# A transformer stack on one core: late normalisation, out-bias, zone weights and router steps moved

## The diff under test

1. Attention 1: the last chunk's NBIAS, normalisation, transposition and copy go from the first tile steps of filling step -2 to later ones (normalised at m = 11 of step -2 into a buffer of its own in AR, turned and copied at m = 1 of step -1). The output bias is added by GpSimd inside the first f0's loop for six chunks, and for the last two after the first keys and queries are stacked. The zeroing of MM0 waits for the first key stack.
2. The f0 loop's hooks for the next stage's normalisation stand at other tiles.
3. The router's chain on VectorE is cut into halves at separate tiles.
4. The zones' raw weights are loaded to other addresses in another order, three at the start of f0's loop, two when the routing weights are used up, three when f0's last products and splits are done; two zones are rounded before f0's last copy, two low halves taken before its end.
5. Preparation for attention 2 is reordered: the output-side products come before the last chunk's transposition and go to bank 6, the bias product goes after the second zone product, GpSimd's early part goes to attention 1, its late part behind the first selection; one of two runs of 12 fillers is gone.

```diff
+        HIGHS = (0, 6, 7, 1, 2, 3, 4, 5)
+        POOL_LO = (6, 2, 7)
+        DVE_LO = (0, 1, 3, 4, 5)
+        LOADS = (0, 1, 2, 6, 7, 3, 4, 5)
...
+        def normed_rows(n, c):
+            return LASTN if to_attention(n) and c == NC - 1 else XN[:, c % 2]
...
@@ f0_dve
-                    if ahead(n) and m == 9 and not first:
+                    if ahead(n) and m == 10 and not first:
                         next_bias(c - 1)
...
             if to_zones(n):
                 next_low(NC - 2)
+                split_low(v, n + 1, DVE_LO[0], ST[n + 1].z_lo2)
             back(NC - 1)
@@ f0_pool
-                    if ahead(n) and m == 8 and c > 0:
+                    if ahead(n) and m == 7 and c > 0:
                         next_power(g, n, c - 1, TPC)
+                    if to_attention(n) and m == 11 and c > 1:
+                        add_out_bias(g, n + 1, c - 2)
...
+            if to_zones(n):
+                split_low(g, n + 1, POOL_LO[0], ST[n + 1].z_lo)
@@ f0_act
-                    if ahead(n) and 10 <= m < 10 + TPC and not first:
-                        next_normed(c - 1, m - 10)
+                    if ahead(n) and m > 10 and not first:
+                        next_normed(c - 1, m - 11)
+                    if ahead(n) and m == MT0 - 1 and not first:
+                        next_normed(c - 1, TPC - 1)
...
+            if to_zones(n):
+                act.wait_ge(S.u_pe, D.u_pe + tiles0)
+                for e in HIGHS[0:2]:
+                    split_high(n + 1, e)
             acc_copy(NC - 1)
@@ a0_pool
+        def add_out_bias(g, n, c):
+            g.wait_ge(N.xn, normed_before(n - 1) + c + 1)
+            xs = X[:, c * TPC:(c + 1) * TPC, :]
+            g.tensor_tensor(xs, xs, T.bo.unsqueeze(1).to_broadcast([P, TPC, H]), ALU.add).then_inc(ST[n].xb, 1)
...
-            sem, count = x_done(n)
-            g.wait_ge(sem, count)
+            g.wait_ge(S.ks, 1)
             g.memset(MM0, 0.0).then_inc(S.zero, 1)
-            for c in range(NC):
-                g.wait_ge(N.xn, normed_before(n - 1) + c + 1)
-                xs = X[:, c * TPC:(c + 1) * TPC, :]
-                g.tensor_tensor(xs, xs, T.bo.unsqueeze(1).to_broadcast([P, TPC, H]), ALU.add).then_inc(S.xb, 1)
+            g.wait_ge(S.qs, 2)
+            for c in (NC - 2, NC - 1):
+                add_out_bias(g, n, c)
+            prep_pool_early(stages.index("a1"))
@@ a0_pe
-                    if m == 4 and i == -2:
+                    if m == 1 and i == -1:
                         FRONT["pe"].next_turn(NC - 1)
@@ a0_act
-                    if m == 0 and i == -2:
+                    if m == 11 and i == -2:
                         for t in range(TPC):
                             FRONT["act"].next_normed(NC - 1, t)
-                    if m == 7 and i == -2:
+                    if m == 1 and i == -1:
                         FRONT["act"].next_copy(NC - 1)
@@ a0_dve
-                    if m == 0 and i == -2:
+                    if m == 8 and i == -2:
                         FRONT["dve"].next_bias(NC - 1)
@@ f1_sp
-            for e in range(E1):
...
+            for i, e in enumerate(LOADS):
+                z_in = zone_sems(n)[i % 4]
+                if i >= 4:
+                    sp.wait_ge(z_in, 32)
+                if e == 6:
+                    sp.wait_ge(F.w_pe, B.w_pe + 2 * NC)
+                if e == 3:
+                    sp.wait_ge(F.gated, B.gated + tiles0)
                 if e == 5:
-                    sp.wait_ge(F.back, B.back + NC)
+                    sp.wait_ge(F.h_lo, B.h_lo + tiles0)
+                sp.dma_start(raw_zone(e)[:, 0, :], a.zone_up[e]).then_inc(z_in, 16)
+                sp.dma_start(raw_zone(e)[:, 1, :], a.zone_down[e]).then_inc(z_in, 16)
+            if n == PREP_IN:
+                sp.wait_ge(F.down, B.down + tiles0)
+                prep_sp_out(n + 1)
@@ prep_act
+            act.wait_ge(ST[n - 1].z_lo, len(POOL_LO))
+            act.wait_ge(ST[n - 1].z_lo2, 2)
@@ f1_pe
                 if n == PREP_IN:
                     prep_pe_heads(n + 1)
+                    prep_pe_out(n + 1)
                 FRONT["pe"].next_turn(NC - 1)
-                keep_busy(pe, bank(0), 12)
-                if n == PREP_IN:
-                    pe.wait_ge(N.xt, turned_before(n))
-                    prep_pe_out(n + 1)
-                    pe.wait_ge(ST[n + 1].prep_copy, 4)
-                    pe.wait_ge(ST[n + 1].prep_lo, 1)
                 keep_busy(pe, bank(0), 12)
...
                 up(z)
+                if n == PREP_IN and z == 1:
+                    prep_pe_bias(n + 1)
+                    pe.wait_ge(ST[n + 1].prep_lo, 1)
@@ f1_act
-                split_high(n, 0)
+                for e in HIGHS[2:]:
+                    split_high(n, e)
                 for t in range(TPC):
                     FRONT["act"].next_normed(NC - 1, t)
-                split_high(n, 1)
-                FRONT["act"].next_copy(NC - 1)
-                for e in range(2, E1):
-                    split_high(n, e)
                 if n == PREP_IN:
                     prep_act(n + 1)
+                FRONT["act"].next_copy(NC - 1)
@@ f1_dve
+                split_low(v, n, DVE_LO[1], S.z_lo2)
                 FRONT["dve"].next_bias(NC - 1)
-                split_low(v, n, DVE_LO[0], S.z_lo2)
-                FRONT["dve"].next_low(NC - 1)
-                for e in DVE_LO[1:]:
+                for e in DVE_LO[2:]:
                     split_low(v, n, e, S.z_lo2)
-                residual()
                 if n == PREP_IN:
                     prep_dve(n + 1)
+                FRONT["dve"].next_low(NC - 1)
+                residual()
@@ f1_pool
-                if n == PREP_IN:
-                    prep_pool_late(n + 1)
...
             for b in range(NB):
                 select(b, early(n) and b > 2)
+                if n == PREP_IN and b == 0:
+                    prep_pool_late(n + 1)
```

More of the change, by code:

```diff
@@ L275, in to_zones, with to_attention @@
             return ahead(n) and stages[n + 1] == "f1"
+        def to_attention(n):
+            return ahead(n) and stages[n + 1] == "a0"
+        def normed_rows(n, c):
+            return LASTN if to_attention(n) and c == NC - 1 else XN[:, c % 2]
         PREP_IN = stages.index("a1") - 1
@@ L280, in program @@
         ROUTE_A1 = names(dict(bank=bank(0), ready=FIRST, smax=NH1 * NB, tokens=0, tanh=0, hidden=2, logits=2, exp=3, softmax=3,
-                              picks=(3, 4, 5), weights=6, spread=7, known=7))
+                              picks=((3, 3), (4, 4), (5, 5)), weights=(6, 6), spread=7, known=7))
         R0 = 6 * MT0
         ROUTE_F0 = names(dict(bank=bank(5), ready=FIRST // 2, smax=0, tokens=R0 + 5, tanh=R0 + 6, hidden=R0 + 7, logits=R0 + 8,
-                              exp=R0 + 9, softmax=R0 + 10, picks=(R0 + 11, R0 + 12, R0 + 13), weights=R0 + MT0,
-                              spread=R0 + MT0 + 2, known=R0 + MT0 + 4))
+                              exp=R0 + 10, softmax=R0 + 10, picks=((R0 + 11, R0 + 12), (R0 + 13, R0 + 14), (R0 + 15, R0 + 16)),
+                              weights=(R0 + 18, R0 + 19), spread=R0 + 20, known=R0 + 22))
         XTC = XT[:, 0:1024].rearrange("p (u n) -> p u n", u=2)
@@ L302, in program @@
         ACC = ar(o + 768, 512)
+        LASTN = ar(6144, 512).rearrange("p (t h) -> p t h", t=TPC)
         HH = [RR[:, 0:512], RR[:, 512:1024], H3[:, 0:512]]
@@ L569, in next_normed @@
                 k = c * TPC + t
-                ins = act.activation(XN[:, c % 2, t, :], X[:, k, :], ACT.Identity, scale=RSTD[:, k:k + 1], bias=NBIAS[:, k:k + 1])
+                ins = act.activation(normed_rows(n, c)[:, t, :], X[:, k, :], ACT.Identity, scale=RSTD[:, k:k + 1],
+                                     bias=NBIAS[:, k:k + 1])
                 if t == TPC - 1:
@@ L680, in next_turn @@
                 for t in range(TPC):
-                    last = pe.transpose(bank(7)[:, t * P:(t + 1) * P], XN[:, c % 2, t, :], ident)
+                    last = pe.transpose(bank(7)[:, t * P:(t + 1) * P], normed_rows(n, c)[:, t, :], ident)
                 last.then_inc(N.tr, 1)
@@ L927, in step @@
                         rounded(i + 2, 1)
+                    if m == 11 and i == -2:
+                        for t in range(TPC):
+                            FRONT["act"].next_normed(NC - 1, t)
                     if m == 10 and now:
@@ L1461, in prep_pe_out, with prep_pe_bias @@
             for h in range(NH1):
-                pe.matmul(bank(7)[0:1, 0:H], R.buv[:, h:h + 1], R.wo[:, h * H:(h + 1) * H], start=(h == 0), stop=False)
-            pe.matmul(bank(7)[0:1, 0:H], ones[0:1, 0:1], T.bo1[0:1, :], start=False, stop=True).then_inc(S.prep_pe, 1)
+                pe.matmul(bank(6)[0:1, 2 * H:3 * H], R.buv[:, h:h + 1], R.wo[:, h * H:(h + 1) * H], start=(h == 0), stop=False)
+            pe.matmul(bank(6)[0:1, 2 * H:3 * H], ones[0:1, 0:1], T.bo1[0:1, :], start=False, stop=True).then_inc(S.prep_pe, 1)
+        def prep_pe_bias(n):
+            S = ST[n]
```

(73 more changed lines are left out.)

12 lines of the change are left out of this document (2 added, 10 removed).

## The computation

```python
x = x + 0.5 * ffn0(LN(x))    # f0: 8 experts, top 2, plus a shared expert; silu(gate) * up, then down
x = x + attn0(LN(x))         # a0: 16 heads of 8, 4 key/value heads; softmax(q k / SCALE); output bias bo
x = x + 0.5 * ffn0(LN(x))    # f0 again
x = x + 0.5 * ffn1(LN(x))    # f1: below
x = x + attn1(LN(x))         # a1: latent attention, 8 heads
x = x + 0.5 * ffn1(LN(x))    # f1 again

def ffn1(x):                                  # 8 "zones", each sequence goes to 3 of them
    h = tanh(x.mean(axis=1) @ W1 + b1)
    top_p, top_i = top_k(softmax(h @ W2 + b2), 3)
    w = one_hot(top_i, 8) weighted by top_p / top_p.sum()
    return x + sum(w[:, e] * (gelu(x @ Wa[e]) @ Wb[e]) for e in range(8))
```

## Baseline

| what | us |
|---|---|
| time, median of 3 runs | 1515.67 (1513.77 to 1516.41) |
| the profiled execution | 1514.86 |
| its span | 1513.1 |
| TensorE busy | 1439.8 (95%) |
| VectorE busy | 1120.1 (74%) |
| ScalarE busy | 975.6 (64%) |
| GpSimd busy | 595.6 (39%) |

### Its profile

How to read it: one execution, slowest core, us unless ns; L and a number is a source line. 1 busy time by engine, 2 the same in 40 slices (tenths; PEclk the granted TensorE clock), 3 DMA queues, 4 the chain that set the end, 5 groups by cost and what they waited for, 6 DMA issues and landing times.

```text
span 1513.1 us, 27605 instructions
## 1 busy us (share of the span) xinstructions
PE 1439.8 (95%) x9752; PEld 1158.4 (77%) x9752; DVE 1120.1 (74%) x2433; ACT 975.6 (64%) x1759; POOL 595.6 (39%) x580
## 2 busy tenths in 40 slices
PE   6999999979999999999999988999979999989998
PEld 6888887765666665688888766989967777769998
DVE  3776777688888888476777786687768888866765
ACT  6456555547777777755665645777736666667886
POOL 4466666630000000025666555667710111136664
PEclk9999999999999999999999998999999999999999
DMA  6000000000000000010000002000000000000001
GB/s 177 1 1 1 1 1 1 1 0 1 1 1 1 1 1 1 2 72 1 1 1 1 1 0 98 1 1 2 1 1 1 2 2 1 2 2 1 16 15 29
DMA packets 13321, 16.88 MB, mean 11 GB/s; under 512 B 768, under 2 KB 10496, under 8 KB 12928
## 3 DMA queue, kind: packets, MB, share of 16 engines
q1 hardware_dynamic: 13184, 15.11, 3.3%
HBM read 13.01 MB, written 2.10 MB: 10 GB/s over the span
## 4 chain that ended last, share of the span: by engine, by line
PE 77%; DVE 10%; ACT 5%; issue 4%; POOL 3%; DMA 1%; SPq 0%; DVEq 0%; POOLq 0%; ACTq 0%
PE PS L623 16%; PE PS L1732 8%; PE PS L651 8%; PE PS L1749 8%; PE PS L772 5%; PE PS L792 5%; PE PS L780 4%; PE PS L1156 2%; PE PS L751 2%; PE PS L1160 2%; PE PS L1131 2%; PE PS L170 2%; PE PS L1113 1%; PE PS L1141 1%; PE PS L1180 1%
## 5 line engine op out<-in xcount | busy, mean ns | idle before, releaser
L531 POOL TENSOR_TENSOR RR<-AR,RR 128x512 fp32r<-128x512 f32 x150 | 193.8, 1292 | 490.1 <-ACT RR L558 484.5
L501 DVE TENSOR_TENSOR AR<-AR,PS 128x512 f32<-128x512 f32 x224 | 153.1, 684 | 91.5 <-PE PS L623 83.5
L593 ACT ACTIVATE AR<-PS 128x512 f32<-128x512 f32 x224 | 132.8, 593 | 132.4 <-PE PS L623 130.4
L891 ACT ACTIVATE AR<-PS 128x512 f32<-128x512 f32 x256 | 152.3, 603 | 85.8 <-PE PS L780 85.1
L968 DVE TENSOR_REDUCE AR<-PS 128x2 f32<-128x512 f32 x256 | 172.3, 685 | 21.9 <-PE PS L772 21.2
L623 PE MATMUL PS<-XHI,WU 128*128 128x512 f32 x448 | 176.7, 394 | 6.9 <-DVE AR L501 6.7
L623 PE MATMUL PS<-XHI,WG 128*128 128x512 f32 x448 | 177.2, 396 | 0.3 <-ACT AR L593 0.3
L505 DVE TENSOR_TENSOR AR<-AR,PS 128x512 f32<-128x512 f32 x224 | 153.9, 687 | 8.0 <-POOL RR L531 0.3
L1826 ACT ACTIVATE PS<-PS 128x1024 f32<-128x1024 f32 x96 | 96.8, 1009 | 65.8 <-PE PS L1732 65.5
L1732 PE MATMUL PS<-XHI,SL 128*128 128x256 f32 x576 | 134.0, 288 | 1.9 <-DVE XTR L1893 1.9
L772 PE MATMUL PS<-XLO,XHI 128*128 128x512 f32 x256 | 130.4, 510 | 5.1 <-DVE XHI L961 2.7
(11 more groups left out here) (276 smaller groups left out, 3520.8 us busy)
## 6 DMA issues: line engine op xcount, KB each, us to landing
X<-in_x SPq DMA_DIRECT2D x4, 512.0 KB, 6.5
RAWZ<-in_zone_up SPq DMA_DIRECT2D x8, 256.0 KB, 3.9
RAWZ<-in_zone_down SPq DMA_DIRECT2D x8, 256.0 KB, 5.0
out_x<-X SPq DMA_DIRECT2D x4, 512.0 KB, 3.2
AR<-in_w SPq DMA_DIRECT2D x1, 1792.0 KB, 11.4
XT<-in_w SPq DMA_DIRECT2D x1, 1608.0 KB, 8.0
XT<-in_sel SPq DMA_DIRECT2D x1, 896.0 KB, 6.3
SM<-in_small SPq DMA_DIRECT2D x1, 857.5 KB, 7.2
```

The costliest lines, as they stand in the source:

```text
L501: v.tensor_tensor(PRD[:, m % 2, :], SIL[:, m % 2, :], bank(2 + m % 2), ALU.mult).then_inc(S.prod, 1)
L531: g.tensor_tensor(HL[k % 3], GAT[:, m % 2, :], HH[k % 3].bitcast(F32), ALU.subtract).then_inc(S.h_lo, 1)
L593: act.activation(SIL[:, m % 2, :], bank(m % 2), ACT.Silu).then_inc(S.silu, 1)
L891: act.activation(PT[:, g % 2, k, 2 * jp:2 * jp + 2, :], bank(2 + m % 2).rearrange("p (j q) -> p j q", j=2), ACT.Exp, scale=SC0).then_inc(S ...
```

## Forecast, written ahead of the run

TensorE, busy 95% of the span, was taken as the bound, so only its waits and fillers could give time. 5.5 - 0.5 + 3 + 11 = 19 us, taking 1515.7 to 1496.5 us; range 1489 to 1505.

## On the chip

Change in run time: -2.2%.

The changed kernel takes 1482.84 us (1481.85 to 1483.52), beside 1516.04 us (1513.77 to 1520.06) for the kernel before in the same comparison: a ratio of 0.978, 95% interval 0.9766 to 0.9794. That is 33.2 us less, where 19 us were forecast and 1489 us was the lower end of the range.

What follows compares the result with a forecast made beforehand.

Steps and rivals of the forecast that it cites:

- The step that failed: Whole kernel: only stretches where TensorE waits or idles on fillers can give time, and the change acts on three.
- neighbouring stretches lose 0.3 us in 30: Second feed-forward stage: TensorE loses 0.3 us in 30 beside the router's stretch, where it is busy 30.18 of 35 us.
- The router's finer steps: Router inside the second feed-forward stage, 860 to 895 us: finer steps should return 3 us.
- Attention 1's start: Start of attention 1: moving late normalisations and bias additions away brings the first score forward, 5.5 us in all.
- ScalarE's term: Start of attention 1: first keys no longer behind four late normalisations of 1.65 us; first score 1.5 to 3 us sooner.
- The additions inside the loop: Feed-forward loop: the additions moved there meet slack; charged at 0.5 us.
- The zone start: First zone stage's start: weights loaded earlier and homed apart, splits ending near 928, one run of fillers; 11 us.
- The slower end: Feed-forward loop: added work delays VectorE and GpSimd over 1.5 us in 14 chunks, zone start unchanged; about 1521 us, slower 0.02.

## Afterwards

### Why the forecast was wrong

The direction was right; the size was not, and one step failed. The forecast was 1496.5 us with a range of 1489 to 1505 (its terms add up to 19 us, which makes 1496.7), and the kernel takes 1482.84, 33.2 us less than before. In the two traces the span is 31.6 us shorter, 12.6 more than forecast: 11.0 of them in the two loops of the routed stage, 2.0 at attention 1's start, minus 1.2 at the zone start, and 0.8 elsewhere.

**The main cause of the surplus** is that two small steps of the next stage's normalisation, GpSimd's power and VectorE's NBIAS, were moved apart by two tiles inside the routed loops. The forecast gave these loops 3 us for the router and minus 0.5 us for added work. They gave 13.5 us (4.4 and 9.1). What it left out was the move of the hooks (the places in the loop where another stage's work is done), in 7 of 8 chunks of both loops. In the kernel before, VectorE came to the four-column NBIAS operation while GpSimd was still computing the power that it needs, waited 2.07 us, then took 1.24 us for it beside GpSimd's next subtraction, and only then did the product that TensorE waits for. With just the power and NBIAS put back at their old tiles, the first loop takes 241.2 us instead of 236.7, the second 242.0 instead of 239.5, and the kernel 1490.85 us, 8.0 more; with ScalarE's normalisations put back as well it takes 1492.59 us, with the same loop lengths. So it is shown that these two hooks and not ScalarE's load are the main cause: 8.0 of the 14.2 us by which the kernel beat the forecast. That they act by VectorE standing for GpSimd is read from the traces: with them 14.5 us of such waits are back in the first loop's 7 chunks, and after the change there are none. What share the wait has and what share the slow 1.24 us no run separates.

**The step that failed** is the sentence that the change acts on three stretches (attention 1's start, the router's chunks, the zone start), which puts the moved hooks at nothing. It was backed by "neighbouring stretches lose 0.3 us in 30". That number was read from TensorE's busy time. A 512-column product is recorded as 0.39 us long while the next starts 0.23 us after it does, so the first 0.16 us of every gap count as busy, and smaller gaps vanish. The weight loads do not overlap so. Windows of 30 us in the second loop (columns: stretch, length, then busy time of PE, PEld, DVE, ACT, POOL, granted clock, DMA share, GB/s), the kernel before:

```profile
665.00:695.00 30.00, 30.00 (x133) 24.82 (x133) 20.84 (x31) 16.90 (x30) 18.28 (x15) 1.00 0.05 21
785.00:815.00 30.00, 29.73 (x136) 24.20 (x134) 22.65 (x40) 18.49 (x34) 18.73 (x17) 1.00 0.00 1
```

and the kernel after:

```profile
774.00:804.00 30.00, 30.00 (x138) 24.86 (x137) 22.50 (x41) 18.61 (x34) 19.38 (x17) 1.00 0.00 1
```

Before, the first chunk, which has no hooks, has 24.82 us of weight loads in 30 and a later one 24.20: 0.62 / 24.82 of 30 is 0.75 us a window, near the 0.63 us a chunk (4.4 / 7) that the change gave back. The busy row showed 0.27. The most direct measure is from one chunk's first product to the next's: mostly 30.57 us before and 29.96 after from the third chunk to the sixth of both loops, 0.61 us each. In one chunk of the kernel before, TensorE's next product starts 0.83 us after the last where 0.23 is usual, which is 0.60. The Trainium skill, page "Perfetto Trace Analysis", section "Identifying the Most-Contended Engine", says that matmul busy time is a poor measure of how near TensorE is to its peak because products are pipelined, and sends the reader to the weight loads. This trace agrees: 0.27 us by the one, 0.75 by the other.

**The router's finer steps: 3 us forecast, right in kind.** With only the router's steps made coarse again the kernel takes 1486.43 us, 3.6 more, and the second loop 243.5 instead of 239.5 us. The hooks alone bring 2.5 of the 9.1 us saved in the second loop, the router alone 4.0. The other 2.6 us have no run of their own; 2.5 of them lie in the seventh chunk, which takes 33.4 us before, 31.9 after, and 31.0 and 31.8 with only the hooks or only the router put back. It looks as if the two delays met there, and the forecast had no term for that.

**Attention 1's start: 5.5 us forecast, 7.5 measured; the mechanism was right, and ScalarE's term too small.** ScalarE's first keys come 3.8 us sooner (from 5.9 to 2.2 us after the last transposition started), not 1.5 to 3, because they had waited for the late statistics and NBIAS as well as for the normalisations' 1.65 us. The path from there to the first score is 3.7 us shorter: four key stacks in 1.14 us for 4.36, one query stack in 0.75 for 1.58; that term was put at 3 to 4. The two parts are in series and add. With the eight additions alone put back at that start, the key stacks take 3.63 us, the start 4.1 us more and the kernel 1488.28 us, 5.4 more; the other 1.3 us go with a lower granted clock behind the last score, 0.83 for 10 us. The additions inside the loop, charged at 0.5 us, cost nothing: 236.7 us with them, 236.8 without.

**The zone start: 11 us forecast, 9.8 measured, and 1.0 in the stage behind it.** VectorE's splitting of the zones' weights into halves was to end near 928 us, 10.4 us after the last transposition; it ends 12.3 us after it, where it was 18.4 before. With six of the eight zones' transfers held until the loop's last product, the start takes 21.6 us instead of 16.1 and the kernel 1489.35 us, 6.5 more. So about 5.5 of the 9.8 us come from transferring earlier. About 4.3 us belong to the weights' new homes, the new order and the dropped fillers together, which no run separates. About, because the same start takes 16.1 or 14.8 us as the granted clock is 0.57 or 1.00 in its preparation products. With 24 fillers instead of 12 the kernel took 1484.8 us (1481.4 to 1487.7), too wide to tell 0 from 2.8 us; in its trace the first zone product comes 0.9 us later than in one with 12 fillers and the same clock.

**The slower end did not come.** It wanted the work added to the loops to delay VectorE and GpSimd by 1.5 us in each of 14 chunks; most chunks became 0.61 us shorter instead, and the added bias work cost nothing. Its time was also summed wrongly: 21 us added to 1515.7, with 5.5 and 3 us still gained and the zone start as it was, makes 1528 and not 1521.

### What to carry to other kernels

Where an engine works its queue in order, look for its small operations that wait on another engine, and try the wait a tile later or its source a tile earlier (here both were moved, and together they brought 8.0 us): the operation's own 0.16 us says nothing of the 3.2 us for which the queue was held. Judge a pipelined TensorE by its weight loads or by the spacing of its starts, and hold a chunk with the side work against one without. When a diff moves many hooks by one tile each, price each of them before calling the stretch untouched.

### What the runs showed of the hardware

Some VectorE operations took as long as GpSimd's instruction beside them. A key stack (TENSOR_SCALAR, 128x256) takes 0.35 us alone and 1.17 us beside GpSimd's additions of 1.2 us each; the NBIAS operation of 4 columns, both inputs in SBUF, takes 0.16 us alone (302.44 us of the kernel after) and beside a GpSimd MEMSET (305.20 us of the kernel before), 1.24 beside a GpSimd subtraction of 1.29, and 2.31 beside a split of 2.35, with which it ends:

```profile
901.09 2.35 POOL L1631 TENSOR_TENSOR ZW<-AR,ZW 128x1024 fp32r<-128x1024 f32 x1
901.15 2.31 DVE L497 SCALAR_TENSOR_TENSOR LN<-LN 128x4 f32<-128x4 f32 x1 [1.24 <-POOL LN L263]
```

Others did not. VectorE's products with an operand in PSUM keep their 0.69 us with GpSimd at work (226.48 and 232.44 us of the kernel before), and BATCH_NORM_STATS2, which reads X alone, took 0.28 us within a GpSimd subtraction (222.75 us of the kernel after). The Trainium skill, page "SBUF — State Buffer", section "SBUF: two separate sides", describes a port pair that VectorE's two-port modes and its operations with two SBUF inputs share with GpSimd as an exclusive lock for a whole instruction. By that rule each such operation waits for one GpSimd instruction, and the trace agrees with 1.24 and 1.29 us, and with 2.31 and 2.35.

The granted clock around the zone start was not the same from one execution to the next. It was 1.00 in all of them up to 4 us after the last transposition's start; then, with the same preparation products on TensorE, it was 0.57 in two traces, 0.79 in one and 1.00 in three, over the same 8 us, and the start took 1.3 us longer at 0.57 (16.1 against 14.8). Where TensorE had stood still for 5.94 us, in the kernel with late transfers, the clock was 0.50 from 903.3 to 911.3 us.
